# Attention sums of a graph network: the second one-hot of a pair is written ahead of the addition of the finished sums, with a drain between them

**Profile.** How to read it: one execution, slowest core, us unless ns; L and a number is a source line. 1 busy time by engine, 2 the same in 40 slices (tenths; PEclk the granted TensorE clock), 3 DMA queues, 4 the chain that set the end, 5 groups by cost and what they waited for, 6 DMA issues and landing times. The chain is left out here.

```text
span 8737.4 us, 141891 instructions
## 1 busy us (share of the span) xinstructions
PE 7098.8 (81%) x36451; PEld 4292.8 (49%) x36452; DVE 3479.0 (40%) x5857; ACT 2532.5 (29%) x4139; POOL 5659.5 (65%) x5492
## 2 busy tenths in 40 slices
PE   1998888888888752388799999999997888888886
PEld 0554444444444422277644444444445565665554
DVE  4887777776444433455621000000003233322223
ACT  4012234556555531165400000000002322332232
POOL 4887888787777730021266766767666777777775
PEclk6999999999999975699999999999998999999998
DMA  4233344556556654354489999999993222222222
GB/s 121 62 104 116 133 160 172 183 207 242 194 208 224 219 176 151 115 175 151 153 306 334 331 337 324 350 338 331 342 325 103 77 77 76 77 77 76 76 77 66
DMA packets 565597, 1608.55 MB, mean 184 GB/s; under 512 B 115426, under 2 KB 313986, under 8 KB 521807
## 3 DMA queue, kind: packets, MB, share of 16 engines
q1 hardware_dynamic: 383332, 1239.32, 40.7%
q0 software_dynamic: 178752, 364.79, 13.6%
q10 hardware_dynamic: 3312, 1.94, 0.1%
HBM read 1122.61 MB, written 483.04 MB: 184 GB/s over the span
## 5 line engine op out<-in xcount | busy, mean ns | idle before, releaser
L895 PE MATMUL wide<-ring 128*128 128x392 bf16 x14112 | 2502.9, 339 | 504.6 <-DVE ring L823 257.0
L496 POOL DMA_INDIRECT z_got<-z_table,z_idx x1568 | 2102.2, 1341 | 595.1 <-issue 428.5
L895 PEld LDWEIGHTS wide<-ring 128*128 128x128 bf16 x14112 | 1408.3, 100 | 1599.0 <-issue 852.3
L1798 POOL DMA_INDIRECT sorted_recs<-dn_rec_in,type_f x1568 | 1528.2, 975 | 716.7 <-issue 444.5
L1889 POOL DMA_INDIRECT l_rows<-h_table,l_recs x1568 | 1583.2, 1010 | 520.4 <-issue 477.2
L1613 PE MATMUL wide<-stream,X 128*128 128x512 f32 (+1 forms) x2548 | 1047.2, 571 | 22.9 <-DVE X L1739 18.2
L371 PE MATMUL wide<-l_rows,l_onehot 128*128 128x128 f32 x3904 | 583.9, 311 | 375.7 <-DVE X L384 375.5
L1065 POOL TENSOR_TENSOR rows<-rows,rel 128x256 f32<-128x256 f32 x196 | 134.9, 689 | 1042.4 <-DMA rows<-z_edges 523.9
L1988 DVE TENSOR_TENSOR l_rows<-l_filters,l_rows 128x1024 f32<-128x1024 f32 x196 | 241.0, 1229 | 1351.9 <-DMA l_rows<-h_table,l_recs 1334.3
L1613 PEld LDWEIGHTS wide<-stream,X 128*128 128x128 f32 x2548 | 468.1, 191 | 568.2 <-issue 548.2
L371 PEld LDWEIGHTS wide<-l_rows,l_onehot 128*128 128x128 f32 x3904 | 534.5, 220 | 418.8 <-DVE X L384 418.7
(11 more groups left out here) (303 smaller groups left out, 6443.2 us busy)
## 6 DMA issues: line engine op xcount, KB each, us to landing
stream<-w_dense SPq DMA_DIRECT2D x252, 1792.0 KB, 9.0
stream<-c_dense SPq DMA_DIRECT2D x84, 1792.0 KB, 8.5
z_edges<-z_got POOLq DMA_DIRECT2D x196, 520.0 KB
rows<-z_edges SPq DMA_DIRECT2D x196, 520.0 KB
c_dense<-A SPq DMA_DIRECT2D x49, 1568.0 KB
w_dense<-A SPq DMA_DIRECT2D x49, 1568.0 KB
c_dense<-H SPq DMA_DIRECT2D x49, 1568.0 KB
w_dense<-H SPq DMA_DIRECT2D x49, 1568.0 KB
```

The lines of the kernel that those rows point to most:

```text
L496: e.indirect_dma_start(out=z_got[:, s, t, :], out_offset=None, in_=z_table, in_offset=bass.IndirectOffsetOnAxis(ap=z_idx[:, s, t:t + 1], a ...
L895: ins = e.matmul(banks[:, bass.ds(to[v], 1), int(m > 0), 0:WC].rearrange("p a x -> p (a x)"), lhsT=slots[:, k, m * P:(m + 1) * P], rhs=slo ...
L1798: e.indirect_dma_start(out=sorted_recs, out_offset=bass.IndirectOffsetOnAxis(ap=pos_i[:, g * TILES + t:g * TILES + t + 1], axis=0), in_=re ...
```

**Starting point.**

| What | Value |
|---|---|
| Median of three runs | 8725.04 us |
| The profiled execution's own time | 8739.11 us |
| Its span in the profile | 8737.4 us |
| TensorE busy over the span | 7098.8 us, 81% |
| VectorE busy over the span | 3479.0 us, 40% |
| Last loop of the attention layer | about 3677 to 4345 us |
| One-hots there (L377) | 488, busy 348.3 us |
| Additions there (L1454) | 245, busy 70.9 us |
| Matmuls there (L1274) | 3904, busy 526.7 us, idle before them 141.6 us |
| Granted TensorE clock, 3780 to 4344 us | 1.00 |

**Reference program.**

```python
z = h @ W.T
e = leaky_relu(s_src[src] + s_dst[dst], 0.01)
m = segment_max(e, dst, n)
num = exp(e - m[dst])
den = segment_sum(num, dst, n)
h_agg = segment_sum((rel_alpha * num / den[dst])[:, None] * z[src], dst, n)
```

**Patch.** In the inner loop the second half's one-hot is written right after the wait for `half_done[1]`; then VectorE drains, and then adds the sums of the pair before. A drain is put behind the loop too, ahead of the last addition.

```diff
                             for h in range(2):
                                 e.wait_ge(half_done[h], c2)
                                 e.sem_inc(note["dve"], 1)
-                                if h:
-                                    add_pair(e)
                                 half_onehot(e, h, b,
                                             dst_f[:, bass.ds(i * (SLOTS * TILES) + s * TILES + 4 * h, 4)].unsqueeze(2)
                                             ).then_inc(half_ready[h], 1)
+                                if h:
+                                    e.drain()
+                                    add_pair(e)
                             e.reg_mov(last_b, b)
+                e.drain()
                 e.reg_alu(other, c2, 1, op=ALU.bitwise_and)
```

**Forecast.** Two TensorE-VectorE handshakes (2.55 and 2.51 us a round) were taken to bound each of 244 pairs; 10 us won against some 12 us lost, about even, gave 8727 us, between 8707 and 8755.

**Effect.** Change in run time: +0.18%.

Over 12 runs each, taken side by side, the changed kernel takes 8748.03 us (8735.97 to 8756.47) and the kernel before 8734.67 us (8722.36 to 8742.43); the ratio is 1.0018, with a 95% interval of 1.0011 to 1.0026: slower by 0.18%. That is 13 us between the two medians, about 16 us by the ratio.

The account below looks back on a forecast made before the run.

Parts of the forecast that it names:

- Two handshakes bound a pair: Attention layer's last loop: TensorE and VectorE hand over two half buffers; rounds take 2.55 us (second half) and 2.51 us (first).
- What is won is 0.04 us a pair, 10 us at most: Last attention loop, 244 pairs: second handshake falls to some 2.34 us, but the first keeps 2.51 us, which caps the gain.
- The second handshake: Second half buffer's round between TensorE and VectorE: 2.55 us, falling to some 2.34 without the addition's 0.21 us.
- I estimate that it just fits or misses by up to 0.1 us: Before the next first one-hot: some 0.5 us are there for the drain, 0.29 us of addition and the loop's register work.
- what I had set down as losses: Whole change in the attention loop: some 12 us lost, about even with 10 us won.
- 0.4 us of delay for free: At each of 49 turns, where VectorE reads new bounds: about 0.4 us of one-hot delay is free, more costs.
- the strongest way to the slower side: VectorE's sequencer can't run ahead past the drain: first one-hots 0.1 to 0.15 us late, bounds 0.2 us beyond slack; 8750 us.

**Why the change made the kernel slower, and where the prediction was right and wrong.**

**The main cause.** The new drain stands right behind the second one-hot and holds VectorE's sequencer until that one-hot has ended, 0.72 us (median) in each of 244 pairs. Before, the sequencer did the loop's register work and the branch under that one-hot, and began the load of the next bounds there. Now it starts on the addition's registers (0.24 us) only when the engine is empty, and on the loop's only when the addition is launched. With the new order kept and the drain moved to the top of the pair, where it lasts 0.11 us (median), the loop took 642.1 us; with the drain behind the one-hot it took 684.0; before the change 666.7. So the place of the drain costs 42 us, the order itself is worth 25 us with a drain still at the top of the pair (no run has the order without any drain), and the balance, 17 us, is the loop's loss; the whole kernel moved from 8734.67 to 8748.03 us (ratio 1.0018, 1.0011 to 1.0026), and with the drain at the top it took 8711.05 us, against 8735.75 us before. The same drain put behind the one-hot in the old order made the kernel 34 us slower than before.

**Why ordinary pairs went from 2.55 to 2.65 us.** Neither VectorE's own chain nor TensorE is the limit by itself: the chain (one-hot to one-hot 0.63, to the addition 1.01, to the next first one-hot 0.88 to 0.90) is 2.52 to 2.54 us. The limit is a round over two pairs. From a first one-hot it is 0.99 us to TensorE's start, 2.05 us for its pair, some 0.25 us until VectorE may write the second half again, and then 1.01 + 0.88 us of drain, addition and registers to the first one-hot after next: 5.18 us, or 2.59 a pair, which is just what two pairs take from 4033.74 to 4038.92. Two neighbouring ordinary pairs take 5.20 us (median, 98 cases; 5.17 at the least), and 5.03 us before. The mean of 2.65 lies higher since more pairs are of the long kind (79 of 2.6 to 2.8 us) than of the short one (59 under 2.6), and 9 take 2.8 us or more.

**Two handshakes bound a pair: right for the kernel before, not for the changed one.** The prediction had VectorE write each half's one-hots when TensorE has read that half, and took each half's round by itself. It had the second one at 2.55 us with the addition's 0.21 us in it, and the first one at 2.51, which the change doesn't touch. With the drain moved to the top of the pair, ordinary pairs had a median of 2.51 us, no less. In the changed kernel the limit is the round over two pairs, which goes through both halves and the drain, and which the prediction did not add up. The 0.99 us from a first one-hot's start to TensorE's is the median in all five kernels.

**"What is won is 0.04 us a pair, 10 us at most": wrong.** With the drain at the top of the pair the order won 25 us, of which only 1.5 are in ordinary pairs. 22.6 are at the 48 turn changes, where I had looked for losses alone. I took TensorE's start at 4029.67, 0.74 us behind a finished one-hot, as slack for VectorE, and did not ask what TensorE was waiting for: its own sequencer, which loads the turn's bounds only once it has passed the wait for the second one-hot of the pair before. That chain takes 2.48 us before and 2.50 us with the drain at the top (medians of 48 turn changes). The second handshake sets when it starts, 0.90 us after the pair's first matmul before and 0.51 us with the drain at the top, and the step from that matmul to the next turn's first one fell as much, from 3.40 to 2.99 us. The rows that ScalarE and GpSimd scale were not what it waited for, as the profile has it 35 times: they had been ready for at least 2.0 us before and 1.7 us with the drain at the top. This is read from the two traces; no run isolated it. The Trainium skill, Perfetto Trace Analysis, Per-engine timelines, has it that a sequencer pushes an instruction into a wait queue and is then free to fetch the next; the trace of the run with the drain at the top agrees, as TensorE's load of the bounds runs from 4005.32 to 4005.91 and the last matmul of the pair ahead of it in the program started only at 4005.68.

**"I estimate that it just fits or misses by up to 0.1 us": right in size for ordinary pairs (0.095 us each, 13.9 us in all), wrong in what was charged.** The prediction took 0.5 us of room for the drain, the addition and the register work. From the end of the second one-hot these take 0.32 + 0.88 = 1.20 us. They come so near to fitting because the second one-hot begins much earlier, 0.61 to 0.79 us after the first in most ordinary pairs (median before 1.19), since TensorE, without its stop at the middle, is done with the pair ahead sooner. The loss against the same order with the drain at the top is 42 us, three and a half times what I had set down as losses (12 us).

**The turns.** I allowed 0.4 us of delay for free. The first one-hot of a turn came 0.52 us later on average, and the next pair took 0.44 us less, so that 3.7 us were lost in all, 0.08 a turn. The slack was of the size I read, but it was also the place where the order could win: with the drain at the top the two distances at a turn are 0.47 us shorter than before, and the drain behind the one-hot used that up.

**The range and the chances.** 8727 us was forecast, 8707 to 8755, with "within 0.2%" at 0.63; 8748.03 lies in it, at a ratio of 1.0018, whose interval (1.0011 to 1.0026) reaches past 0.2%. Of the 21 us between forecast and result some 10 are the base: the kernel before had 8725.04 us in three runs and 8734.67 in twelve. What came is the strongest way to the slower side as the prediction named it, a sequencer that can't run ahead past the drain, put there at 8750 us. That 8750 is so near is in part luck, as it stands on the lower base. The centre was 2 us above before and the change cost 13 to 16: it weighed gain and loss as about even, and both were more than twice as large as set down (25 us for 10, 42 us for 12). That two such errors nearly cancelled was luck too.

**What to carry to other kernels.**

A drain costs what the sequencer could have done under the instruction it waits for: if what it guards allows it, put it where the engine is nearly empty, such as just ahead of a wait (0.11 us here against 0.72), and not between a long instruction and the loop's register work. In a loop of two engines that hand buffers to each other, add up rounds over two pairs as well as over one, and for each engine its sequencer's chain of branch, load and registers (2.5 us of it set TensorE's start at each turn of the kernel before). When an engine idles although its operands are ready, look for what its sequencer is doing before calling the gap slack, and before believing the releaser that the profile names.

**What the runs showed of the hardware.**

- Without a drain between, VectorE's sequencer runs ahead of the engine, past instructions that are not yet under way: with the drain at the top, the second one-hot began at 4011.66, the registers after the addition were handled at 4011.94, and the addition itself began only at 4012.27, 0.08 us before the one-hot's recorded end.
- A drain lasts until the engine is empty: 0.72 us (median) behind a 0.69 us one-hot, 0.30 us behind a 0.29 us addition, 0.11 us (median; 0.02 at the least) at the top of the pair. Behind it the next instruction starts later by its register work besides: 0.32 us from the one-hot's end to the addition.
- A load of eight bounds into registers holds a sequencer for 0.59 to 0.60 us on TensorE and on VectorE; with branches and register moves around it, 2.48 us pass on TensorE before and 2.50 us with the drain at the top (medians of 48) from the wait for the second half to the next turn's first matmul.
- Every 128x512 one-hot of over 720 ns (17 to 78 in a trace, most take 0.69 us) lies over a time in which GpSimd scales rows; why, no run isolated.
